# Thirty transposes of the identity on TensorE in the first stage of an attention and mixture-of-experts kernel

### What does this kernel compute?

```python
# x: (2, 1024, 256); 16 heads of 128 + 64; q rank 192, kv rank 64; 32 experts of 96, top 8
xn = layernorm(x)
q_latent, kv_latent = xn @ wq_down, xn @ wkv_down
q = concat(q_latent @ wq_nope, rope(q_latent @ wq_rope))     # per head
k = concat(kv_latent @ wk_nope, rope(kv_latent @ wk_rope))
v = kv_latent @ wv_up
attn = softmax(causal(q @ k.T / sqrt(192))) @ v @ wo
w = softmax of the top 8 of (xn @ gate_w.T), 0 for the other experts
ffn = sum over e of w[:, e] * ((silu(xn @ w_gate[e].T) * (xn @ w_up[e].T)) @ w_down[e].T)
return x + attn + ffn
```

### What does the change do?

PE gets a helper that transposes the identity into `ps_y`, a PSUM bank that nothing has written yet; the result is never read. It is called 24 times right after the wait for `ident`, ahead of the transposes of the first four token tiles, and six times after the wait for `wl`, ahead of the first key latent.

```diff
+            def keep_busy(count):
+
+                for _ in range(count):
+                    nc.tensor.transpose(ps_y[:, 0:P], ident[:, :], ident[:, :])
+
...
             pe.wait_ge(ident_loaded, 16)
+            keep_busy(24)
             turn(0, [side(0, "FA")[0], side(0, "KR0")[0]])
             pe.wait_ge(wl_loaded, 16)
+            keep_busy(6)
             key_latent(0, ps_gu)
             turn(1, ps_s)
             turn(2, [ps_v[:, k * QN:(k + 1) * QN] for k in range(2)])
```

### What does the profiler show before the change?

One profiled execution on the slowest core, in us unless ns is written; L12 is line 12 of the kernel. 1 busy time (PEld: TensorE's weight loads), 2 busy tenths in 40 slices (PEclk: granted clock), 3 DMA queues, 4 the chain that ended last, 5 costly groups with the idle time before them and its releaser, 6 DMA issues.

```text
span 240.5 us, 3465 instructions; the slowest of 8 cores (238.5 to 240.5 us)
## 1 busy us (share of the span) xinstructions
PE 218.7 (91%) x1150; PEld 176.4 (73%) x1150; DVE 173.0 (72%) x429; ACT 101.9 (42%) x239; POOL 69.9 (29%) x59
## 2 busy tenths in 40 slices
PE   0399679999999999999999999999999899989993
PEld 0256576788688958896789678976896589568972
DVE  1987996878986757993799378937896679665234
ACT  2167332637415371538153806282526252806310
POOL 4010060166103901291119201931084109400000
PEclk9999995999999999999999999999999999999999
DMA  5999900757202372235322582055208300000001
GB/s 157 268 323 319 250 34 24 186 129 256 68 3 64 90 188 90 68 85 160 121 68 34 123 211 72 12 165 188 65 3 234 82 3 1 0 0 3 1 0 44
DMA packets 12274, 25.20 MB, mean 105 GB/s; under 512 B 1472, under 2 KB 6880, under 8 KB 12256
## 3 DMA queue, kind: packets, MB, share of 16 engines
q1 hardware_dynamic: 12112, 24.91, 36.3%
q10 hardware_dynamic: 144, 0.07, 0.2%
HBM read 24.67 MB, written 0.29 MB: 104 GB/s over the span
## 4 chain that ended last, share of the span: by engine, by line
PE 74%; DVE 13%; ACT 5%; issue 4%; DMA 2%; SPq 0%; DVEq 0%
PE ps_gu L431 16%; PE ps_s L365 12%; PE ps_v L379 11%; PE ps_y L441 7%; PE ps_m L337 5%; PE ps_s L370 3%; PE ps_y L418 3%; PE ps_m L411 3%; DVE qf L755 2%; PE ps_m L291 2%; DMA routing<-in_xk 2%; PE ps_gu L273 2%; DVE ksin L717 2%; DVE kcos L718 2%; PE ps_m L346 1%
## 5 line engine op out<-in xcount | busy, mean ns | idle before, releaser
L431 PE MATMUL ps_gu<-xown,raw 128*128 128x256 f32 x192 | 47.4, 391 | 0.6 <-DVE hf L808 0.5
L365 PE MATMUL ps_s<-qf,kf 128*128 128x256 f32 (+7 forms) x256 | 42.8, 305 | 0.0
L431 PEld LDWEIGHTS ps_gu<-xown,raw 128*128 128x128 f32 x192 | 37.2, 196 | 6.8 <-issue 1.6
L940 POOL TENSOR_TENSOR kf<-kcos,ksin 64x512 f32<-64x512 f32 x30 | 39.6, 1320 | 3.3
L771 DVE CUSTOM_DVE_ANT_0 ps_m<-ps_m,dmask 128x512 f32<-128x512 f32 x48 | 32.5, 711 | 10.6 <-PE ps_m L337 10.0
L936 POOL TENSOR_TENSOR ksin<-ksin,sink 128x512 f32<-128x512 f32 x15 | 19.6, 1307 | 66.7 <-DVE ksin L717 66.1
L365 PEld LDWEIGHTS ps_s<-qf,kf 128*128 128x128 f32 x256 | 37.3, 191 | 1.3
L379 PE MATMUL ps_v<-prob,vst 128*128 128x128 f32 (+7 forms) x120 | 35.1, 407 | 0.0
L337 PE MATMUL ps_m<-khi,qhi 128*128 128x512 f32 x48 | 25.8, 573 | 4.3 <-ACT bfold L563 2.3
L594 ACT ACTIVATE prob<-ps_s 128x512 f32<-128x512 f32 (+2 forms) x40 | 21.7, 550 | 13.8 <-PE ps_s L370 13.6
L928 POOL TENSOR_TENSOR rope_lo<-raw_a,rope_hi 128x384 fp32r<-128x384 f32 x8 | 8.0, 999 | 66.5 <-ACT rope_hi L553 66.5
(11 more groups left out here) (130 smaller groups left out, 306.6 us busy)
## 6 DMA issues: line engine op xcount, KB each, us to landing
raw<-in_e SPq DMA_DIRECT2D x24, 384.0 KB, 4.7
raw_a<-in_a SPq DMA_DIRECT2D x8, 512.0 KB, 7.3
raw_b<-in_b SPq DMA_DIRECT2D x8, 480.0 KB, 6.6
routing<-wT_scratch SPq DMA_DIRECT2D x4, 192.0 KB, 4.3
routing<-wT_scratch SPq DMA_DIRECT2D x12, 64.0 KB, 4.3
routing<-wT_scratch SPq DMA_DIRECT2D x8, 96.0 KB, 4.1
routing<-in_xk SPq DMA_DIRECT2D x2, 256.0 KB, 4.2
routing<-in_xk SPq DMA_DIRECT2D x1, 512.0 KB, 7.5
```

The lines of the kernel that those rows point to most:

```text
L365: nc.tensor.matmul(ps_s[U % 2][:, at:at + w], kf[b][:, e, keys_of], qf[b][:, e, own], start=at == 0, stop=False, skip_group_check=True)
L431: mm = nc.tensor.matmul(ps_gu[:, at:at + QN], raw[s][:, w], xown[:, k, :], start=k == 0, stop=k == 1, skip_group_check=True)
L940: nc.gpsimd.tensor_tensor(kf[n % 2][HALF[e], e, cols], kcos[HALF[e], cols], ksin[HALF[e], cols], ALU.add).then_inc(k_sum, 1)
```

### How fast was the old version?

| | us |
|---|---|
| median of 3 runs | 242.21 |
| the profiled execution, slowest core's device time | 242.28 |
| its span in the trace, core 1 | 240.5 |
| spans of the eight cores | 238.5 to 240.5 |

### Faster or slower?

Run time went up by 0.99%.

The kernel after takes 244.67 us against 242.14 us for the kernel before in the same measurement: ratio 1.0099, 95% interval 1.0067 to 1.0131. A second measurement gave 244.84 against 242.24 us, ratio 1.0083 (1.0051 to 1.0115). The change makes the kernel about 0.9% slower. The ratios are the ones that the measurement itself gives, and they can differ by up to 0.25% from the quotient of two medians. Ratios and spans leave out three slow executions of 270 to 274 us, one of the kernel before and two of the kernel without the six transposes.

What follows compares the result with a forecast made beforehand. The prediction took a chain through PE, ACT and a transfer as the bound. Full pace (chance 0.6) gains 0.35 to 1.05 us, otherwise 1.4 us is lost; it forecast 241.6 us, range 240.4 to 243.8, without an explicit sum.

Steps and rivals of the forecast that it cites:

- The first key latent is on the chain: PE's first four latent matmuls, 3.75 us to 16.15; ACT's order then fixes the second key latent's start at 19.03.
- estimated 5.8: 24 transposes from ident's landing: 5.8 us, to 9.5 or 10.0, a harmless spill past the first tokens.
- estimated 0.7 and 1.4: Six transposes behind the wait for wl, on the chain: 1.4 us, or 0.7 us at half of that.
- 0.35 to 1.05 us given for that case: Transposes bring PE to full pace: key latent ends at 15.1 to 15.8, the rest moves this much earlier; chance 0.6.
- wl alone keeps the first key latent until 12.37 us: Before the first key latent: PE's wait for the weight load ended with wl's transfer at 12.37 us.
- at full pace or not: First key latent: at full pace (chance 0.6) it ends at 15.1 to 15.8 us, if not at 17.6.
- a fall in the idle time ahead of wl: PE's pace falls again before wl lands, so the six transposes only delay: 243.6 us.
- the other case alone: Transposes bring PE to full pace by the first key latent, the rest 0.35 to 1.05 us earlier; chance 0.6.
- as the prediction had added up (17.6): Key latent's end without full pace: 12.4 + 1.4 + 3.75 = 17.6 us, 1.4 us later.
- the 243.6 us of that case: Kernel time if transposes don't raise PE's pace, or it falls again before wl, and the six only delay.
- The stretch at half clock near 38 us should stay.: PE's half-clock stretch near 38 us stays, as PE's waits before it are not touched; no size given.
- the whole early gain reaches the end: At full pace, everything after the first key latent moves 0.35 to 1.05 us earlier through ACT.

### Why was the prediction wrong?

The forecast was 241.6 us with a range to 243.8; the kernel took 244.67 us, 1.0% slower than before instead of 0.25% faster. Point by point:

**What held.** The first key latent is on the chain. With only the six transposes added, behind the wait for wl (the weights of the latents), the second key latent started 0.55 us later on the mean core and the kernel was 0.3% slower. The 24 transposes end before or about when the first tokens come and do no harm there (5.4 us at most, estimated 5.8). The six take 0.71 us at full clock and 1.33 us at half (estimated 0.7 and 1.4). Transposes do raise PE's clock: where it stays up, the key latent takes 1.88 us instead of 3.75, and the second one starts at 17.68 us on average, 1.1 us ahead of the mean core before, a little over the 0.35 to 1.05 us given for that case.

**A misread wait.** The prediction held that wl alone keeps the first key latent until 12.37 us. Core 1 of the kernel before:

```profile
wl<-in_wl SPq DMA_DIRECT2D x1, 416.0 KB, 9.1
...
2.80 0.46 SPq L183 DMA_DIRECT2D wl<-in_wl  x1
...
11.17 1.08 ACT L539 ACTIVATE prob<-ps_m 128x512 f32<-128x512 f32 x2 [3.58 <-PE ps_m L252]
```

The load of wl lands at 2.80 + 9.1 = 11.9 us, and ACT's copy of the turned tokens ends only at 12.25, so the copy held the key latent, with wl close behind it. It was so on six of the eight cores. With the change the eight transposes of the tokens take 1.4 to 1.5 us instead of 1.94, the copy ends at 11.45 on core 2, and wl alone holds PE, until 11.5 to 12.8 us on the eight cores. So what the faster transposes gained was mostly lost again in a longer wait for wl.

**The step that failed: one outcome for the whole chip.** The prediction took "at full pace or not" as a single draw with a chance of 0.6, and priced both for one core. It is drawn on each core apart. PE has nothing to do for 1.5 to 2.3 us between its first eight token transposes and the arrival of wl, and in that time, or just behind it, the granted clock falls back to half on some cores: in the profiled execution on three of eight, with waits of 2.33, 2.29 and 1.89 us, while four with 1.48 to 1.61 us and one with 2.05 us kept it. In a second profiled execution of the same kernel it was six of eight. The kernel ends with its slowest core, so the gain on five cores counted for nothing. The prediction did name the mechanism, a fall in the idle time ahead of wl, but as a case with 0.4 for all cores, and its forecast of 241.6 us is the other case alone. What mattered was the chance that at least one core of eight is in the bad case, and that happened in both profiled executions. In nine of the kernel's eleven executions some core's mean granted clock was 0.961 or 0.962, and in the 45 executions of the kernel before that ran beside the experiments none was under 0.974.

The price of the bad case for one core was right in the first profiled execution. On its slowest core the first key latent ended at 13.98 + 3.62 = 17.60 us, as the prediction had added up (17.6), and the second started at 20.48 instead of 19.03. The time still lay beyond the 243.6 us of that case and the upper end of the range: the profiled execution's time lies 2.7 us above its slowest span, and before it was 1.8 us. In the second one the slowest core was later by more, as wl landed at 13.6 us there.

The Trainium skill's page "TensorE: Matmul & The Clock Gate", Part 1 (The HAM clock gate), says that the monitor behind the clock runs freely and isn't reset when a kernel starts, so that the point of the change differs from run to run. The traces fit that, without proving it: one core lost the clock after a wait of 1.89 us and another kept it through 2.05 us.

**The main cause.** On the slowest core, which has lost the clock, the six transposes run at half clock on the chain, 1.33 us, and buy nothing: the key latent behind them takes 3.62 us, as slow as before (3.75). Before, that core had no such work. On the other two cores that lost it the key latent took 3.00 and 2.66 us, so a part came back, but their second key latents, at 19.47 and 19.61 us, were still later than on any core before (19.25). The number that shows it: on average over seven and nine executions the slowest core's span grew by 1.75 us with the change and by 0.39 us with the 24 transposes alone, a difference of 1.36 us, known to about 0.6 us either way. With the waiting time filled ahead of the wait for wl instead, no core of the profiled execution lost the clock early, and the kernel took 0.9987 times the time of before instead of 1.0083 to 1.0099.

**"The stretch at half clock near 38 us should stay."** This was too simple, and with it the sum by which the whole early gain reaches the end. It stayed, but it differs from core to core: in the profiled execution before, three of eight cores had theirs over by 34 us, where it costs nothing, and needed 22.6 us from the second key latent to the third gate and up product (an expert product at 41 to 45 us); the others needed 24.1 to 24.4. After, no core was at 22.6 and seven at 24.2 to 24.4; in a second profiled execution of the changed kernel it was two and six. A part of the early gain is lost there: on the five cores that kept the clock the second key latent starts 1.1 us earlier than the mean core before, but their spans are only 0.5 us shorter (239.2 against 239.7 us). That the change makes this stretch worse can't be told from chance with so few cores. Its price is clear: with PE kept busy in the waits ahead of it, all eight cores took 22.6 us, and the changed kernel's time fell by about 2 us, back to that of before (ratio 1.0003). Of these 2 us, some 1.6 are in the slowest span; the rest is the part that is open below. With the early and the late waits filled and nothing behind the wait for wl, the kernel took 240.8 us, ratio 0.9944. So a clock that stays up is worth more than the forecast's gain, but it takes filler in the later waits too. The change places its transposes so that the clock can fall between them, and puts six of them where they delay.

**What stays open.** The slowest span accounts for 1.75 us of the loss. The time lies another 0.5 us further above that span with the change (2.3 to 2.5 us on average) than before and in every other variant (1.8 to 1.9). In 7 of its 11 executions this extra is about 0.6 us or more. No trace shows where it goes. Of the 1.75 us, some 0.4 come with the 24 transposes alone; a later landing of wl, in the last section, is a candidate that was not tried.

### What carries over to other kernels?

Filler work that is to keep the clock up has to stand ahead of a wait, in time that is idle anyway, and has to cover the last gap before the work that should profit; behind the wait it is on the chain and costs twice as much on just those cores where it failed (1.33 against 0.71 us). When a kernel runs on eight cores and the metric is the slowest, price an event that can differ between cores by its bad case, and look at the spans and granted clocks of all cores, not of one. Here a gain of some 0.5 us on five cores, with a wider spread, was a loss.

### What did the runs show of the hardware that was not expected?

- The clock can fall soon after PE stops. On core 2 the granted clock was at half for most of the stretch from 11 to 12 us, with PE idle only since 10.32 us and busy for most of the time from 3.24 us on. It can also fall when PE is at work again: on core 5 of the second profiled execution PE waited for wl for 1.68 us, ran the six at full clock from 12.23 us (0.72 us), and the clock fell at about 13.0, so that the key latent took 3.54 us all the same.
- The granted clock of a profile can read 1.00 where PE runs at half: in the kernel before it does so from 12 to 16 us, where four 128x512 matmuls take 3.75 us, and they take 1.98 us at 19.03. The Trainium skill's page "TensorE: Matmul & The Clock Gate", in "Seeing it yourself", warns that these trace events have been seen to be unreliable; here the pace of a known matmul was the better witness at the start of the kernel.
- wl landed later in every kernel that has the 24 transposes. Issue time plus the time to landing, mean of the eight cores of the profiled execution: 11.8 us before, 11.9 with the six alone, 12.4 with the 24 alone, 12.2 and 12.8 with the change, 12.5 to 12.8 in the three variants with more filler. Why was not tried, and the cores of one execution aren't independent. A later wl makes the wait longer, and on the slowest core of the second profiled execution it was 13.6 us.
